# Another buffer for the second norm's rows, and a new order of setup and last batch, in a fused attention and feed-forward kernel

## The edit

The second norm's rows `xn2` move from the last rows of `probs` into the second half of `regrouped_rows`, which shares its place with the remainders `rows_l`; both halves of a batch use the same place in turn. The waits follow: `normalize_ffn` waits for the next batch's queries instead of its split keys, and for the turn of the first half before it writes the second. ScalarE takes the second half of the next keys after the first half of the hidden rows. Reciprocals of the sums and several row maxima stand earlier in VectorE's order. In the last batch all eight tiles have slots of their own, and two feed-forward rows stand between the hidden pairs. In the setup the signs of `w2` move from VectorE to GpSimd, loads and places change, and the first six score tiles stand ahead of the other work.

```diff
-            diag = sb("diag", [P, C, P], F32, place)
-            w1s = sb("w1s", [P, J, D], F32, place)
+            sb("gap_d", [P, C, P], F32, place)
+            w2s = sb("w2s", [P, C, H], F32, place)
...
+        diag = ys[:, 0, :].rearrange("p (c k) -> p c k", c=C)
...
-        def p_slot(q):
-
-            return q if q < T - 1 else TH - 1
+        def p_slot(b, q):
+
+            return TH - 1 if q == T - 1 and b < B - 1 else q
...
         def xn2(t):
-            return probs32[:, t // TH, LAST_ROW, (t % TH) * D:(t % TH + 1) * D]
+            return regrouped_rows[:, 1, (t % TH) * D:(t % TH + 1) * D]
...
             def regroup_probs(b, q):
                 sp.wait_ge(exp_set, T * b + q + 1)
-                if q == T - 1:
+                if q == T - 1 and b < B - 1:
                     sp.wait_ge(pv_summed, N2 * b + 1)
+                elif q == T - 1:
+                    sp.wait_ge(kl_set, N2 * (b + 1))
+                if b == 0 and q == 5:
+                    sp.wait_ge(signs2_set, 1)
...
             for n in range(N2):
                 split_keys(0, n)
+            root_attention(1)
             lo_values(0)
-            root_attention(1)
+            pool.wait_ge(w2_loaded, 16)
+            pool.tensor_scalar(sw2[:], w2s[:], 0.0, None, ALU.is_gt).then_inc(pos2_set, 1)
+            pool.wait_ge(alphas_set, C)
+            pool.wait_ge(pos2_set, 1)
+            pool.tensor_scalar(w2s[:], w2s[:], 0.0, None, ALU.is_lt).then_inc(neg2_set, 1)
+            pool.wait_ge(neg2_set, 1)
+            pool.tensor_tensor(sw2[:], sw2[:], w2s[:], ALU.subtract).then_inc(signs2_set, 1)
...
-                    if more and r in (2, 3, 5):
-                        lo_probs(b + 1, (2, 3, 5).index(r))
+                    if more and r in (2, 4, 6):
+                        lo_probs(b + 1, r // 2 - 1)
...
             def normalize_ffn(b, tiles):
                 s = b % X_SLOTS
                 for q in tiles:
-                    if q % TH == 0 and b < B - 1:
-                        act.wait_ge(kl_set, N2 * (b + 1) + q // TH + 1)
+                    if q == 0 and b < B - 1:
+                        act.wait_ge(q_summed, QG * (b + 2))
+                    elif q == 0:
+                        act.wait_ge(hidden, J * b)
+                    if q == TH:
+                        act.wait_ge(x2_turned, N2 * b + 1)
...
                 if more:
                     hi_keys(b + 1, 0)
-                    hi_keys(b + 1, 1)
                 normalize_ffn(b, range(0, 4))
                 hi_rows_ffn(b, 0)
+                if more:
+                    hi_keys(b + 1, 1)
+                hi_outputs(b, 1)
                 load_table(b, ACT.Gelu)
-                hi_outputs(b, 1)
                 gelu_pairs(b, range(0, 1))
                 if more:
                     hi_values(b + 1, range(0, 2))
                 normalize_ffn(b, range(4, 6))
-                gelu_pairs(b, range(1, 2))
+                gelu_pairs(b, range(1, 3))
                 normalize_ffn(b, range(6, 8))
-                gelu_pairs(b, range(2, 4))
+                gelu_pairs(b, range(3, 4))
+                hi_rows_ffn(b, 1)
                 if more:
                     hi_values(b + 1, range(2, QG))
-                hi_rows_ffn(b, 1)
...
+                invert_sums(b, 0)
                 turn_probs(b, 7)
                 if more:
                     lo_queries(b + 1, range(3, QG))
-                invert_sums(b, 0)
...
+                row_max(b + 1, 0)
                 lo_rows_ffn(b, 1)
                 split_pair(b, 3)
-                if more:
-                    row_max(b + 1, 0)
-                    row_max(b + 1, 1)
-                for k in range(4, J):
+                row_max(b + 1, 1)
+                for k in range(4, J - 1):
                     split_pair(b, k)
...
+                if not more:
+                    turn_rows_ffn(b, 1, more)
+                    for r in range(0, 2):
+                        ffn_row(b, r, more)
+                    for k in range(4, J):
+                        hidden_pair(b, k)
+                    for r in range(2, T):
+                        ffn_row(b, r, more)
+                    return
+                scores(b + 1, 0)
                 turn_rows_ffn(b, 1, more)
-                if more:
-                    scores(b + 1, 1)
+                scores(b + 1, 1)
                 for k in range(4, J):
                     hidden_pair(b, k)
...
-                ffn_row(b, 0, more)
-                ffn_row(b, 1, more)
+                for r in range(0, 3):
+                    ffn_row(b, r, more)
                 scores(b + 1, 2)
-                ffn_row(b, 2, more)
                 scores(b + 1, 3)
```

More of the change, by code:

```diff
@@ L75, in preln_attention_ffn @@
             sb("gap_b", [P, J // 2, D], F32, place)
-            w2s = sb("w2s", [P, C, H], F32, place)
             sw1 = sb("sw1", [P, J, D], F32, place)
+            w1s = sb("w1s", [P, J, D], F32, place)
         probs = sb("probs", [P, 2, T, S], F32R)
@@ L168, in preln_attention_ffn @@
             sem(n) for n in ("x2_turned", "x2h_set", "x2l_set", "hidden", "gelu_set", "gh_set", "gl_set"))
+        pos2_set, neg2_set, signs2_set = (sem(n) for n in ("pos2_set", "neg2_set", "signs2_set"))
         ffn_summed, ffn_scaled, y_set, table_loaded = (
@@ L192, in tiles_of, with order_in_half, first_slot, regrouped @@
             return range(n * TH, (n + 1) * TH)
-        def p_slot(q):
-            return q if q < T - 1 else TH - 1
[L198 to L203, removed]
+        def p_slot(b, q):
+            return TH - 1 if q == T - 1 and b < B - 1 else q
+        def order_in_half(b, n):
+            return sorted(tiles_of(n), key=lambda q: p_slot(b, q))
+        def first_slot(b, n):
+            return p_slot(b, order_in_half(b, n)[0])
         def exps(q):
             return g[:, (q + 2) % G_SLOTS, :]
[L208 to L218, removed]
+        def regrouped(b, q):
+            return probs32[:, 0, p_slot(b, q), :]
+        def pt(b, q):
+            return probs32[:, 1, p_slot(b, q), :]
+        def pth(b, q):
+            return probs[:, 0, p_slot(b, q), :]
+        def ptl(b, q):
+            return probs[:, 1, p_slot(b, q), :]
         def rows_t(n):
@@ L283, in _ @@
             sp.dma_start(mask_bc[:], mask.partition_broadcast(P)).then_inc(mask_loaded, 16)
-            sp.dma_start(w1s[:], w1.rearrange("(j p) d -> p j d", p=P)).then_inc(w1_loaded, 16)
-            sp.dma_start(w2s[:], w2.rearrange("(c p) h -> p c h", p=P)).then_inc(w2_loaded, 16)
             sp.dma_start(wo[:], Wo.rearrange("(c p) d -> p c d", p=P)).then_inc(wvo_loaded, 16)
@@ L289, in _ @@
                 load_rows(1, n)
+            sp.dma_start(w1s[:], w1.rearrange("(j p) d -> p j d", p=P)).then_inc(w1_loaded, 16)
+            sp.dma_start(w2s[:], w2.rearrange("(c p) h -> p c h", p=P)).then_inc(w2_loaded, 16)
             sp.dma_start(bias_bc[:], bo.partition_broadcast(P)).then_inc(bcast_loaded, 16)
@@ L299, in regroup_probs @@
                 for i in range(QUADS):
-                    sp.dma_start(regrouped(q)[i * QUAD:(i + 1) * QUAD, :],
+                    sp.dma_start(regrouped(b, q)[i * QUAD:(i + 1) * QUAD, :],
                                  exps(q)[:, i * (S // QUADS):(i + 1) * (S // QUADS)]).then_inc(p_back[q % QUEUED], 16)
@@ L331, in _ @@
                 regroup_rows(1, n)
+                regroup_probs(0, TH + n)
             for b in range(B):
-                for q in range(TH, T):
+                for q in range(TH if b > 0 else TH + N2, T):
                     regroup_probs(b, q)
@@ L381, in lo_probs @@
                 for n in parts:
-                    pool.tensor_tensor(ptl(q)[:, half(n)], pt(q)[:, half(n)],
-                                       pth(q)[:, half(n)].bitcast(F32), ALU.subtract).then_inc(ptl_set, 1)
+                    pool.tensor_tensor(ptl(b, q)[:, half(n)], pt(b, q)[:, half(n)],
+                                       pth(b, q)[:, half(n)].bitcast(F32), ALU.subtract).then_inc(ptl_set, 1)
             def root_attention(b):
@@ L506, in hi_probs @@
                 act.wait_ge(pt_set, T * b + q + 1)
-                act.activation(pth(q), pt(q), ACT.Copy).then_inc(pth_set, 1)
+                act.activation(pth(b, q), pt(b, q), ACT.Copy).then_inc(pth_set, 1)
             def hi_outputs(b, n):
@@ L568, in _ @@
             hi_values(0, range(QG))
[L569 to L572, removed]
             def signs1(pieces):
@@ L578, in signs1 @@
                     act.activation(sgn1[:, c, half(n)], ps[:, QO_BANK + k % 2, :], ACT.Copy).then_inc(sgn1_set, 1)
[L580 to L584, removed]
             exponentials(0, 0)
@@ L588, in _, with mean_sizes1 @@
             act.activation(Nh[:].rearrange("p c d -> p (c d)"), ps[:, 7, :], ACT.Copy).then_inc(nh_set, 1)
-            signs1(range(0, 2))
-            exponentials(0, 1)
-            signs1(range(2, 2 * C))
[L592 to L600, removed]
+            act.wait_ge(w2_loaded, 16)
```

(198 more changed lines are left out.)

## The computation

```python
def attn(x, Wq, bq, Wk, bk, Wv, bv, Wo, bo):
    Q = x @ Wq.T + bq; K = x @ Wk.T + bk; V = x @ Wv.T + bv
    scores = jnp.einsum('bqd,bkd->bqk', Q, K) / jnp.sqrt(d)
    scores = scores * gaussian_mask(S)          # exp(-0.5*((pos - S/2)/(S/4))**2)
    return jnp.einsum('bqk,bkd->bqd', softmax(scores), V) @ Wo.T + bo

def ffn(x, w1, b1, w2, b2):
    bw1 = mean(|w1|, axis=1) * sign(w1)
    h = gelu(x @ bw1.T + b1)
    bw2 = mean(|w2|, axis=1) * sign(w2)
    return h @ bw2.T + b2

x = x + attn(layernorm(x), ...)
x = x + ffn(layernorm(x), ...)
```

## Baseline

| what | value |
|---|---|
| time, median of 3 | 1593.41 us (1593.0 to 1603.3) |
| profiled execution, its own time | 1601.16 us |
| its span | 1599.4 us |
| TensorE busy | 1472.0 us (92%) |
| VectorE busy | 1049.8 us (66%) |
| ScalarE busy | 878.9 us (55%) |
| GpSimd busy | 975.6 us (61%) |
| granted clock, mean share of full speed | 0.976 |

### One profiled run, no edit

The page is one execution under the profiler, slowest core; times in us unless marked ns, Lnnn a source line. Parts: engine busy times, 40 slices in busy tenths (PEclk is TensorE's granted clock), DMA queues, the critical chain, the costliest instruction groups (busy, mean ns, idle before and its releaser), DMA issues.

```text
span 1599.4 us, 21090 instructions
## 1 busy us (share of the span) xinstructions
PE 1472.0 (92%) x7709; PEld 1245.5 (78%) x7709; DVE 1049.8 (66%) x1576; ACT 878.9 (55%) x1238; POOL 975.6 (61%) x1033
## 2 busy tenths in 40 slices
PE   6899999899998999999899998999999999998996
PEld 4678778787787878778787787878778777787876
DVE  7766676666776667666566766666766666764544
ACT  4655564555646455564555655556564555645432
POOL 3656747656675766647566476566747666475543
PEclk9899999999999999999999999999999999999999
DMA  5625516264270735516245261633606355260421
GB/s 185 112 66 78 134 22 122 68 95 117 44 164 4 118 93 79 132 20 115 78 82 130 37 132 44 106 105 61 151 1 119 93 79 133 32 128 26 72 61 27
DMA packets 107939, 138.50 MB, mean 87 GB/s; under 512 B 11822, under 2 KB 95164, under 8 KB 107836
## 3 DMA queue, kind: packets, MB, share of 16 engines
q1 hardware_dynamic: 107808, 137.15, 41.5%
q10 hardware_dynamic: 28, 0.01, 0.0%
HBM read 37.49 MB, written 16.78 MB: 34 GB/s over the span
## 4 chain that ended last, share of the span: by engine, by line
PE 33%; DVE 16%; ACT 15%; DMA 12%; POOL 11%; SPq 7%; issue 5%; ACTq 0%; DVEq 0%; POOLq 0%
PE ps L980 11%; DMA probs<-g 10%; PE ps L1044 8%; PE ps L954 7%; SPq L300 6%; ACT g L542 4%; DVE probs L726 4%; POOL rstd L397 3%; ACT probs L519 3%; POOL kl L374 3%; ACT g L501 3%; POOL probs L382 2%; POOL nmr L400 2%; DVE xin L743 2%; DVE st L747 2%
## 5 line engine op out<-in xcount | busy, mean ns | idle before, releaser
L382 POOL TENSOR_TENSOR probs<-probs 128x512 fp32r<-128x512 f32 x256 | 341.3, 1355 | 191.9 <-ACT probs L507 191.9
L980 PE MATMUL ps<-probs,xnh 128*128 128x512 f32 x1024 | 299.7, 409 | 6.2 <-ACT probs L507 6.1
L1057 PE MATMUL ps<-sgn,probs 128*128 128x256 f32 x1024 | 249.8, 284 | 11.3 <-DVE ys L770 9.7
L1058 PE MATMUL ps<-sgn,probs 128*128 128x256 f32 x1024 | 248.1, 283 | 0.0
L726 DVE STREAM_TRANSPOSE probs<-probs 128x1024 f32<-128x1024 f32 x128 | 159.2, 1243 | 134.5 <-DMA probs<-g 134.2
L507 ACT ACTIVATE probs<-probs 128x1024 fp32r<-128x1024 f32 x128 | 135.6, 1059 | 201.5 <-DVE probs L726 201.2
L980 PEld LDWEIGHTS ps<-probs,xnh 128*128 128x128 f32 x1024 | 200.3, 199 | 51.4 <-issue 9.1
L542 ACT ACTIVATE g<-ps,cols,alpha 128x512 f32<-128x512 f32 x256 | 183.1, 772 | 87.9 <-PE ps L1044 87.9
L1044 PE MATMUL ps<-rows_h,sgn 128*128 128x512 f32 x512 | 202.6, 396 | 26.5 <-DVE rows_l L753 26.5
L420 POOL TENSOR_TENSOR xin<-xin,ys 128x256 f32<-128x256 f32 x128 | 93.9, 738 | 191.7 <-DVE ys L770 191.7
L1057 PEld LDWEIGHTS ps<-sgn,probs 128*128 128x128 f32 x1024 | 195.8, 191 | 18.2 <-DVE ys L770 13.0
(11 more groups left out here) (114 smaller groups left out, 2644.4 us busy)
## 6 DMA issues: line engine op xcount, KB each, us to landing
probs<-g SPq DMA_DIRECT2D x512, 128.0 KB, 3.5
xrow<-in_L_attn_x_dram SPq DMA_DIRECT2D x32, 512.0 KB, 8.3
xin<-in_L_attn_x_dram SPq DMA_DIRECT2D x32, 512.0 KB, 8.7
out_dram<-xin SPq DMA_DIRECT2D x31, 512.0 KB, 4.7
regrouped_rows<-xn SPq DMA_DIRECT2D x120, 128.0 KB, 4.6
w1s<-in_L_ffn_w_dram SPq DMA_DIRECT2D x1, 1024.0 KB, 10.2
w2s<-in_L_ffn_w_dram SPq DMA_DIRECT2D x1, 1024.0 KB, 11.6
mask_bc<-mask_dram SPq DMA_DIRECT2D x1, 512.0 KB, 7.2
```

The lines of the kernel that those rows point to most:

```text
L382: pool.tensor_tensor(ptl(q)[:, half(n)], pt(q)[:, half(n)], pth(q)[:, half(n)].bitcast(F32), ALU.subtract).then_inc(ptl_set, 1)
L980: last = pe.matmul(ps[:, PV_BANK + c, :], xv[:, j, tile(c)], probs[:, lo, first:first + TH, tile(j)], start=k == 0, stop=k == len(parts) - 1)
L1057: pe.matmul(bank, probs[:, 0, r, tile(j)], sgn2[:, j, :], start=j == 0, stop=False)
L1058: last = pe.matmul(bank, probs[:, 1, r, tile(j)], sgn2[:, j, :], start=False, stop=j == J - 1)
```

## On the chip

Change in run time: -2.5%.

| what | before | changed |
|---|---|---|
| time, median | 1598.36 us (1593.0 to 1606.88, 4 runs) | 1560.99 us (1557.88 to 1561.66, 4 runs) |
| ratio, 95% interval | | 0.975 (0.9714 to 0.9786) |
| span of the profiled execution | 1599.4 us | 1558.9 us |
| TensorE busy | 1472.0 us (92%) | 1465.9 us (94%) |
| granted clock, mean share of full speed | 0.976 | 0.970 |

A forecast was written before the change was run, and what follows sets the result against it. TensorE, busy 92% of the span, was taken to set the time, the rest mostly a few repeated waits. Gains summed to 68 us, less a tenth for new waits: 1593 less 62 is 1531 us, range 1508 to 1556.

The forecast's parts named there:

- The turn of the second norm's rows: First-half turn, waiting 47.6 us for GpSimd's key split: rows given another home save nearly 3 us in 15 batches, about 42 us.
- The hidden rows: Hidden layer's second half, waiting 26.5 us for remainders: taking high parts and remainders ahead of other work saves about half, 12 us.
- The waits behind those removed: TensorE's waits expected to turn up behind the removed ones: a tenth of the 68 us sum left for them.
- the way to no gain: Later key split and new orders hold TensorE at scores and second-half norms, setup slower: 1598 us; within 1% 0.07, slower 0.03.
- The last batch: Eighth tile's regrouping no longer waits for the first weighing: of 8.7 us lost by TensorE, 7 counted as gain.
- The feed-forward rows between the hidden pairs: Last batch: feed-forward rows fill the last hidden wait, up to 3 us gained.
- The setup: Before the batches: the 6.3 us wait for the second weights' signs goes, slower GpSimd takes that work; 4 us gain counted.

## Looking back

### Why the prediction was wrong

The direction was right, and the size was not: the forecast was 1531 us with a range to 1556, a gain of 62 us; measured were 1561 us, a gain of 37 on the 1598 us of the kernel before. The buffer alone brought the kernel to 1536.7 us. In the whole change more than half of what its other parts had won is lost again by one reorder, the later copy of the second half of the next keys: without it the kernel took 1504.3 us.

- **The turn of the second norm's rows.** The forecast was that a buffer of their own frees these rows from the split of the keys, and it counted 42 us. This held: the first half's turn, which had waited about 3 us in 15 batches, waits in none, neither in the changed kernel nor with the buffer changed alone. What is left of 47.6 us in the changed kernel, 11.2, lies at the turn of the second half.
- **The hidden rows.** Half of a wait of 26.5 us was counted, 12 us; all of it went, and by the reorders, since with the buffer changed alone 25.7 us of it stayed.
- **The waits behind those removed: the step that failed.** The forecast took off a tenth of the gain for them, 6 us. The changed kernel has a new wait of 47.1 us at the projection of the weighed rows, 3.3 us in 14 of 16 batches. It is the main cause of what is missing. Because ScalarE copies the second half of the next keys later, GpSimd idles some 3 us before it splits them; the reciprocal roots for the batch after next stand behind that split in GpSimd's program, VectorE's centering of that batch's rows waits for the roots (78.1 us), and the remainders that TensorE needs stand behind the centering in VectorE's program. With the centering alone, one instruction of 0.17 us, moved behind these remainders, the wait was 0.5 us and the kernel took 1502.2 us, 0.938 of before. With the keys' copy put back alone, the wait was 4.4 us and the kernel took 1504.3 us. The forecast named keys that are split later as the way to no gain, but looked for the damage at the scores and the second half of the norm, and did not follow the order of GpSimd's and VectorE's programs to the projection. At the second half of the norm the damage was small: its turn waits 11.2 us, and 23.3 us once the centering or the keys' copy is put right. What causes this wait no run settles.
- **The clock, not counted at all.** Only idle time was summed. Behind most of the long waits TensorE also worked for some microseconds at half speed, with a granted clock of 0.50 or 0.51: 16 products took 6.00 us behind the old wait and 3.88 us away from one. Not every wait was followed by it: of thirteen stretches of 100 us, from 100 to 1400 us, four kept a clock of 1.00 in the kernel before and none in the changed one. With the new wait at the projection this stayed (mean granted clock 0.976 before, 0.970 after); with the centering moved or the keys' copy put back it was 0.99. It is why mending a wait of 47 us brought 59 us, although another wait grew by 12: TensorE's busy time fell by 28.0 us for the same products. And it is why the buffer alone, which took 44.6 us of waits at the turn away, brought 63 us. The Trainium skill, in "TensorE: Matmul & The Clock Gate", section "Part 1: The HAM clock gate", says that "the default state is throttled, and activity releases the throttle", with 1.2 and 2.4 GHz as the two levels; the trace agrees, with 1.00 in the stretch ahead of a wait of 3.35 us, 0.50 in five microseconds of work behind it, and 1.00 again after that.
- **The last batch.** A gap of 8.7 us between two stretches of weighing was counted as 7 us of gain. Most of the gap was not idle: the projection of the first half lies in it, and TensorE waited 3.6 of the 8.7 us. After the change the gap is 6.7 us (from 1493.0 to 1499.8), so 2.0 came of it, the wait for the eighth tile. The feed-forward rows between the hidden pairs were counted with up to 3 us; from the last batch's first turn to the end only 1.3 us are gone. The last hidden wait, 3.6 us, went, but the second half's turn now waits 4.0 us there instead of 2.6.
- **The setup.** 4 us of gain were counted, and the stretch up to the first turn of batch 0 became 2.9 us longer, although a wait of 2.8 us at that turn went with the buffer. The 6.3 us wait for the second weights' signs went, but TensorE now waits 5.0 us for VectorE's copies of the value bias and 4.2 us for a high part of the probabilities. With the buffer changed alone and the old setup, that turn began at 98.3 us, 4.1 us earlier than in the changed kernel (102.4). Which part of the new setup costs this was read from the traces alone and is not shown; no run took the setup apart.

That the measured time lies only 5 us outside the range is partly luck. A wait that was not foreseen and clock time that was not counted work against each other: without the late copy the kernel took 1504.3 us, and that lies outside the range on its other side, 1508 us.

### What to carry to other kernels

When an instruction is moved later, follow what stands behind it in the program of every engine down the chain, not only what reads its result: here a centering that nothing needed for half a batch held the critical remainders, because it stood ahead of them in its engine's program. An instruction whose input comes from a late chain belongs behind everything that the critical engine needs now. And price a wait of TensorE of some 3 us with the slower products behind it: here the removal of 47 us of such waits was worth 59, with 12 us of another wait grown in their place.

### What the runs showed of the hardware

VectorE's subtraction that makes the remainders of the next batch's rows, from which its queries are projected (L721), two inputs in SBUF, took 1.18 us in the shortest case and up to 4.10 us in the changed kernel. The timeline of that kernel shows one such case beside GpSimd's additions:

```profile
727.91 2.86 POOL L415 TENSOR_TENSOR xin<-xin,bias_bc 128x256 f32<-128x256 f32 x4
...
729.04 2.82 DVE L721 TENSOR_TENSOR rows_l<-probs,rows_h 128x1024 fp32r<-128x1024 f32 x1
```

GpSimd's four additions end at 730.77, and VectorE's instruction ends at 731.86, 1.09 us later, about the time that it takes alone. The Trainium skill, in "SBUF — State Buffer", section "SBUF: two separate sides", calls the port pair that the two engines share an "exclusive lock", also for a VectorE instruction with two SBUF inputs beside a GpSimd one that reads SBUF; this row agrees. In the changed kernel VectorE is busy 48 us longer (1098.1 for 1049.8 us), 26 us of it in this line (61.9 for 36.0) and 21 us in the hidden layer's remainders (184.2 for 163.2), but this is not what cost the time: the kernel with the centering moved has 1091.9 us of it and takes 1502.2 us.
